# Attention with the mask added by a product with the identity, full-width sink tiles and a reordered period

**Trace summary.** One profiled execution on the slowest core, in us unless ns is written; L12 is line 12 of the kernel. 1 busy time (PEld: TensorE's weight loads), 2 busy tenths in 40 slices (PEclk: granted clock), 3 DMA queues, 4 the chain that ended last, 5 costly groups with the idle time before them and its releaser, 6 DMA issues.

```text
span 2766.1 us, 35048 instructions; the slowest of 8 cores (2758.6 to 2766.1 us)
## 1 busy us (share of the span) xinstructions
PE 2660.6 (96%) x13323; PEld 1235.9 (45%) x13472; DVE 751.1 (27%) x1464; ACT 536.4 (19%) x1013; POOL 156.4 (6%) x296
## 2 busy tenths in 40 slices
PE   6998888888999999999999999999999999999999
PEld 3544444444444444444444444444444444444444
DVE  4517777777444211111111011111111111101111
ACT  3425555555322200001111000000000011100000
POOL 0000000000000100000000000000000000000000
PEclk9999999999999999999999999999999999999999
DMA  8500010303644684444444667664444444446661
GB/s 214 161 7 16 17 24 9 54 1 78 153 159 167 163 150 77 76 77 76 77 77 76 137 130 144 137 129 85 76 77 77 76 77 76 77 77 137 127 124 55
DMA packets 72939, 257.61 MB, mean 93 GB/s; under 512 B 8388, under 2 KB 8900, under 8 KB 66244
## 3 DMA queue, kind: packets, MB, share of 16 engines
q0 software_dynamic: 43584, 159.40, 34.3%
q1 hardware_dynamic: 29192, 95.94, 10.3%
HBM read 376.95 MB, written 37.75 MB: 150 GB/s over the span
## 4 chain that ended last, share of the span: by engine, by line
PE 89%; DVE 3%; issue 3%; ACT 2%; DMA 2%; DVEq 0%; ACTq 0%; POOL 0%; POOLq 0%
PE pb L603 22%; PE pb L615 22%; PE pb L643 22%; PE pb L490 7%; PE pb L475 5%; PE pb L432 2%; PE pb L446 2%; PE pb L519 2%; DVE stats L713 2%; ACT ex L836 1%; PE pb L521 1%; DVE pb L711 1%; ACT q L819 1%; DMA wvt_sb<-wvt 1%; PE pb L507 1%
## 5 line engine op out<-in xcount | busy, mean ns | idle before, releaser
L603 PE MATMUL pb<-xn2T,wr 128*128 128x512 bf16 x2816 | 622.1, 379 | 1.1 <-DVE x L685 1.1
L615 PE MATMUL pb<-xn2T,wr 128*128 128x512 bf16 x2816 | 622.1, 379 | 0.0
L603 PEld LDWEIGHTS pb<-xn2T,wr 128*128 128x128 bf16 x2816 | 275.4, 98 | 333.6 <-issue 1.5
L615 PEld LDWEIGHTS pb<-xn2T,wr 128*128 128x128 bf16 x2816 | 275.6, 98 | 331.9
L893 ACT ACTIVATE silu<-pb,gs_sb 128x512 f32<-128x512 f32 x176 | 120.8, 687 | 1385.9 <-PE pb L603 1385.9
L643 PE MATMUL pb<-wr,h_a 128*128 128x512 bf16 x1510 | 331.1, 379 | 3.7 <-DVE h_b L755 2.4
L475 PE MATMUL pb<-xnT,wqb 128*128 128x512 bf16 x975 | 235.4, 380 | 55.7 <-ACT q L819 53.5
L643 PE MATMUL pb<-wr,h_b 128*128 128x512 bf16 x1248 | 275.9, 379 | 1.7
L643 PEld LDWEIGHTS pb<-wr,h_a 128*128 128x128 bf16 x1536 | 150.1, 98 | 183.7 <-issue 2.9
L755 DVE SCALAR_TENSOR_TENSOR h_a<-pb,us_sb,silu 128x512 bf16<-128x512 f32 x96 | 72.1, 751 | 587.8 <-PE pb L615 587.8
L490 PE MATMUL pb<-wot,ao 128*128 128x512 bf16 x997 | 223.9, 381 | 6.1 <-DMA wot<-wot 2.5
(11 more groups left out here) (67 smaller groups left out, 1451.7 us busy)
## 6 DMA issues: line engine op xcount, KB each, us to landing
wr<-gt POOLq DMA_DIRECT2D x88, 512.0 KB, 5.0
wr<-ut POOLq DMA_DIRECT2D x88, 512.0 KB, 5.0
wr<-dnt POOLq DMA_DIRECT2D x88, 512.0 KB, 5.0
xb<-xo SPq DMA_DIRECT2D x16, 1024.0 KB, 10.1
x<-xo SPq DMA_DIRECT2D x16, 1024.0 KB, 5.0
x1spill<-x SPq DMA_DIRECT2D x16, 1024.0 KB, 4.7
x1r<-x1spill SPq DMA_DIRECT2D x64, 256.0 KB, 14.5
out<-osb SPq DMA_DIRECT2D x64, 256.0 KB, 10.8
```

Source lines behind the costliest of these rows:

```text
L603: ins = e.matmul(ph(4 * (i % 2) + grp), lhsT=wring[w % NSLOT][:, 128 * dc:128 * dc + 128], rhs=xn2T[grp][:, :, dc, :], start=(dc == 0), st ...
L615: ins = e.matmul(ph(4 * (i % 2) + 2 + grp), lhsT=wring[(w + 1) % NSLOT][:, 128 * dc:128 * dc + 128], rhs=xn2T[grp][:, :, dc, :], start=(dc ...
```

**Timings so far.**

| | us |
|---|---|
| Time, median of 3 runs (lowest to highest) | 2913.22 (2767.79 to 3214.21) |
| The profiled execution: its own time | 2767.61 |
| The profiled execution: span of the slowest core | 2766.1 |

**Task.**

```python
def attn(x, wq, wk, wv, wo):                 # 16 query heads, 4 key heads, width 128
    q, k, v = (x @ wq.T), (x @ wk.T), (x @ wv.T)     # split into heads
    scores = einsum('bhtd,bhsd->bhts', q, k) / sqrt(128)
    mask = (k <= q) & ((k < 4) | (k >= q - 255))     # a window of 256 and 4 sinks
    attn = masked_softmax(scores, mask)
    return einsum('bhts,bhsd->bhtd', attn, v) @ wo.T

def ffn(x, gate_w, up_w, down_w, gate_s, up_s, down_s):   # 2048 -> 5632 -> 2048
    g, u = (x @ gate_w.T) * gate_s, (x @ up_w.T) * up_s
    return ((silu(g) * u) @ down_w.T) * down_s

x = x + attn(layernorm(x), ...)              # x: (4, 4096, 2048) float32
x = x + ffn(layernorm(x), ...)
```

**Change tried.** The scores of a head get three products in one accumulation: window keys, sink keys, and the mask as a product of the identity with the mask tile (256 of its columns for query tiles 3 to 15, all 388 for tiles 0 to 2). VectorE's addition goes. The 4 sink probabilities are transposed as a full tile of 128 columns and their product with the values contracts over 128 rows, the value rows beyond the sinks being set to zero once; heads with an odd number have their sinks ahead of the window, so that two heads lie side by side. The order of the work within a period changes on all three engines, and the fillers move by half a filler.

```diff
-        e.matmul(ph(j)[:, 0:384], lhsT=q, rhs=keys(kv, 128 * qi, 384), start=True, stop=True)
-        ins = e.matmul(ph(j)[:, 384:SC_N], lhsT=q, rhs=keys(kv, HALO + TOK, SINK),
-                       start=True, stop=True)
+        window, sinks = score_cols(j)
+        e.matmul(ph(j)[:, window], lhsT=q, rhs=keys(kv, 128 * qi, 384), start=True, stop=False)
+        e.matmul(ph(j)[:, sinks], lhsT=q, rhs=keys(kv, HALO + TOK, SINK), start=False, stop=False)
+        if qi < 3:
+            e.matmul(ph(j)[:, sinks], lhsT=idb, rhs=mkb[:, qi, 384:SC_N], start=False, stop=False)
+            ins = e.matmul(ph(j)[:, window], lhsT=idb, rhs=mkb[:, qi, 0:384], start=False, stop=True)
+        else:
+            ins = e.matmul(edges(ph(j)[:, window]), lhsT=idb,
+                           rhs=edges(mkb[:, 3, 0:384]), start=False, stop=True)
...
 # p_transposes
-            for s in range(3):
-                e.transpose(out=ptv[:, s, j, :], in_=prb[:, j, 128 * s:128 * s + 128], identity=idb)
-            ins = e.transpose(out=ptv[0:4, 3, j, :], in_=prb[:, j, 384:SC_N], identity=idb)
+            for s in range(4):
+                at = 384 + 4 * (j % 2) if s == 3 else 392 * (j % 2) + 128 * s
+                ins = e.transpose(out=ptv[:, s, j, :], in_=prb[:, h, at:at + 128], identity=idb)
 # p_times_v
-            for s in range(3):
-                e.matmul(ph(4), lhsT=values(kv, qi + s, 128), rhs=ptb[u % 2][:, s, :, :], ...)
-            e.matmul(ph(4), lhsT=values(kv, 18, 4), rhs=ptb[u % 2][0:4, 3, :, :], ...)
+            for s in range(4):
+                ins = e.matmul(ph(4), lhsT=values(kv, qi + s if s < 3 else 18),
+                               rhs=ptb[u % 2][:, s, :, :], start=(s == 0), stop=(s == 3))
...
 # TensorE's period
-        for c in range(LEAD):
+        for c in range(LEAD - 1):
             project_q(c, 0)
             project_q(c, 1)
+        project_q(LEAD - 1, 0)
         for p in range(UNITS):
             scores(p, 0)
-            filler(p, 0)
+            filler(p - 1, 1)
+            scores(p, 1)
             if p:
                 p_transposes(p - 1, 0)
                 p_transposes(p - 1, 1)
-            scores(p, 1)
-            filler(p, 1)
+            filler(p, 0)
             if p:
                 p_times_v(p - 1)
+        filler(UNITS - 1, 1)
...
 # VectorE: row_max loses its tensor_add, and the period is
+            if p < UNITS:
+                row_max(p, 0)
             if p:
                 normalise(p - 1, 1)
+            if p + LEAD > 64:
+                add_o(p + LEAD - 65)
             if p < UNITS:
-                row_max(p, 0)
+                row_max(p, 1)
             if p:
                 e.tensor_copy(ptb[(p - 1) % 2][:, :, 0:2, :], ptv[:, :, 0:2, :])
             if p < UNITS:
-                row_max(p, 1)
                 normalise(p, 0)
...
 # ScalarE's period
         for p in range(UNITS):
+            if p >= 2:
+                ao_out(p - 2)
+            if p + LEAD - 1 < 64:
+                q_out(p + LEAD - 1)
             exponents(p, 0)
             if p:
                 pt_out(p - 1)
             exponents(p, 1)
-            if p + LEAD < 64:
-                q_out(p + LEAD)
-            if p:
-                ao_out(p - 1)
+        ao_out(UNITS - 2)
```

More of the change, by code:

```diff
@@ L145, in build_nc @@
     exb = [sb(f"ex_{i}", 194976 + 3200 * i, [128, 4, 400], BF16) for i in range(2)]
-    prb = sb("pr", 201376, [128, 4, 400], BF16)
-    ptb = [sb(f"pt_{i}", 204576 + 4096 * i, [128, 4, 4, 128], BF16) for i in range(2)]
+    prb = sb("pr", 201376, [128, 2, 784], BF16)
+    ptb = [sb(f"pt_{i}", 204512 + 4096 * i, [128, 4, 4, 128], BF16) for i in range(2)]
     aob = [sb(f"ao_{kv}", off, [128, 4, TOK], BF16)
@@ L182, in build_nc, with pair, score_cols @@
     ptv = tps.rearrange("p (j s q) -> p s j q", s=4, j=4)
-    def pair(h, lo, hi):
-        return pbt[h].rearrange("p (j n) -> p j n", j=2)[:, :, lo:hi]
+    def pair(h, first, dims):
+        return bass.AP(pbt[h].tensor, first, [list(pbt[h].ap[0])] + dims)
+    def score_cols(j):
+        return (slice(4, SC_N), slice(0, 4)) if j % 2 else (slice(0, 384), slice(384, SC_N))
     def edges(ap):
-        return ap.rearrange("p j (s w) -> p j s w", s=3)[:, :, 0:3:2, :]
-    def mask_of(m, lo, hi):
-        return mkb[:, m, lo:hi].unsqueeze(1).to_broadcast([128, 2, hi - lo])
+        return ap.rearrange("p (s w) -> p s w", s=3)[:, 0:3:2, :]
     nc.const_aps.register(F32, 1.0 / D, cst_sb[:, 0:1])
@@ L216, in keys, with values @@
         return kvb[:, kv, lo:lo + n]
-    def values(kv, t, rows):
-        return kvb[0:rows, kv, VOFF + 128 * t:VOFF + 128 * t + 128]
+    def values(kv, t):
+        return kvb[:, kv, VOFF + 128 * t:VOFF + 128 * t + 128]
     def q_chunk(c):
@@ L289, in build_nc @@
     tp_done, xt_done = sem("tp_done"), sem("xt_done")
-    vp_done, v_done = sem("vp_done"), sem("v_done")
+    vp_done, v_done, vz_done = sem("vp_done"), sem("v_done"), sem("vz_done")
     kp_done, k_done = sem("kp_done"), sem("k_done")
@@ L294, in build_nc @@
     wo_ld = [sem(f"wo_ld{i}") for i in range(4)]
-    sc_done, mask_done, max_done, ex_done = (sem("sc_done"), sem("mask_done"),
-                                             sem("max_done"), sem("ex_done"))
+    sc_done, max_done, ex_done = sem("sc_done"), sem("max_done"), sem("ex_done")
     den_done, rec_done, pr_done = sem("den_done"), sem("rec_done"), sem("pr_done")
@@ L388, in gpsimd @@
     def gpsimd(e):
+        e.memset(kvb[:, :, VOFF + 128 * 18:KW], 0.0).then_inc(vz_done, 1)
         e.wait_ge(x_ld[0], 16)
@@ L500, in scores @@
                 e.wait_ge(v_done, NB)
+                e.wait_ge(mk_ld, 16)
             if u % 4 == 0 and h == 0:
@@ L506, in scores @@
                 q = q_set(u // 4)[:, j, 128 * (qi % 4):128 * (qi % 4) + 128]
-                e.matmul(ph(j)[:, 0:384], lhsT=q, rhs=keys(kv, 128 * qi, 384),
-                         start=True, stop=True)
-                ins = e.matmul(ph(j)[:, 384:SC_N], lhsT=q, rhs=keys(kv, HALO + TOK, SINK),
-                               start=True, stop=True)
+                window, sinks = score_cols(j)
+                e.matmul(ph(j)[:, window], lhsT=q, rhs=keys(kv, 128 * qi, 384),
+                         start=True, stop=False)
+                e.matmul(ph(j)[:, sinks], lhsT=q, rhs=keys(kv, HALO + TOK, SINK),
+                         start=False, stop=False)
+                if qi < 3:
+                    e.matmul(ph(j)[:, sinks], lhsT=idb, rhs=mkb[:, qi, 384:SC_N],
+                             start=False, stop=False)
+                    ins = e.matmul(ph(j)[:, window], lhsT=idb, rhs=mkb[:, qi, 0:384],
+                                   start=False, stop=True)
+                else:
+                    ins = e.matmul(edges(ph(j)[:, window]), lhsT=idb,
+                                   rhs=edges(mkb[:, 3, 0:384]), start=False, stop=True)
             ins.then_inc(sc_done, 1)
@@ L515, in p_transposes @@
                 e.wait_ge(pt_act if h else pt_dve, u)
+            e.wait_ge(pr_done, 4 * u + 2 * h + 2)
             for j in (2 * h, 2 * h + 1):
-                e.wait_ge(pr_done, 4 * u + j + 1)
-                for s in range(3):
[L519 to L522, removed]
+                for s in range(4):
+                    at = 384 + 4 * (j % 2) if s == 3 else 392 * (j % 2) + 128 * s
+                    ins = e.transpose(out=ptv[:, s, j, :], in_=prb[:, h, at:at + 128],
+                                      identity=idb)
             ins.then_inc(ptp_done, 1)
@@ L530, in p_times_v @@
                 e.wait_ge(ao_done, u)
-            for s in range(3):
[L532 to L535, removed]
+            for s in range(4):
+                ins = e.matmul(ph(4), lhsT=values(kv, qi + s if s < 3 else 18),
+                               rhs=ptb[u % 2][:, s, :, :], start=(s == 0), stop=(s == 3))
+            ins.then_inc(pv_done, 1)
         def filler(p, part):
@@ L542, in filler @@
                 project_o(f - 64, part)
-        for c in range(LEAD):
+        for c in range(LEAD - 1):
             project_q(c, 0)
             project_q(c, 1)
-        e.wait_ge(xt_done, NB)
+        project_q(LEAD - 1, 0)
         for p in range(UNITS):
             scores(p, 0)
-            filler(p, 0)
+            filler(p - 1, 1)
+            scores(p, 1)
             if p:
@@ L703, in row_max @@
         def row_max(u, h):
-            qi = u % NQI
             e.wait_ge(sc_done, 2 * u + h + 1)
[L706 to L714, removed]
+            e.reduce_max(s_max[u % 2][:, 2 * h:2 * h + 2], pair(h, 0, [[512, 2], [1, SC_N]]),
+                         AX.X, negate=True).then_inc(max_done, 1)
         def normalise(u, h):
@@ L725, in normalise @@
             for j in (2 * h, 2 * h + 1):
-                e.tensor_scalar_mul(prb[:, j, 0:SC_N], exb[k][:, j, 0:SC_N],
+                at = SC_N * (j % 2)
+                e.tensor_scalar_mul(prb[:, h, at:at + SC_N], exb[k][:, j, 0:SC_N],
```

(11 more changed lines are left out.)

**Estimate beforehand.** TensorE was taken to pace the 64 attention units: 7.95 - 0.88 - 0.86 + 0.6 = 6.8 us, 6.65 to 7.0 with VectorE's lateness. Saving 1.15 us x 64 = 74 us gives 2767 - 74 = 2693 us, range 2668 to 2725.

**Effect.** The edit saved 3.2% of the run time.

The changed kernel takes 2677.62 us (2677.24 to 2678.10, 4 runs). The ratio to the kernel before is 0.9675, 95% interval 0.9652 to 0.9698: 3.25% faster, 90 us. The median of before (2840.51 us over 4 runs) holds runs in which the cores of one die had a lower clock; every comparison here is with its other runs, at 2767 us, and the times of the experiments are medians over executions without it as well.

A forecast was written before the change was run, and what follows sets the result against it.

The forecast's parts named there:

- The paced part: The 64 attention units, 7.95 us apart and paced by TensorE: the only part to change, to 6.65 to 7.0 us.
- The wait for the bank of the query projection: Query projection waiting for ScalarE's copy of bank 5: 0.88 us per unit, expected gone through the new order.
- The narrow tiles: Sink transposes and value product on TensorE: full width saves 0.76 us per unit on transposes, 0.1 on the product.
- The mask products: Four added TensorE products per unit, 0.11 us each, identity loads up to 0.06: 0.45 to 0.7; twelve full-width units 0.3 more.
- The sum: TensorE's time per attention unit: 7.95 - 0.88 - 0.86 + 0.6 = 6.8 us, or slightly less.
- VectorE's lateness: VectorE's maximum and normalising before the transposes end at most 0.3 us late, added in part: 6.65 to 7.0 us per unit.
- The counter-case: Exponents behind query copy, then transposes, copies, value product in one chain: period 8.1 us, 2777 us; chances 0.22 within 2%, 0.04 slower.

**Why the prediction was right in direction and too small.**

The main cause of the 90 us is two things on TensorE's path. Full-width sink tiles are worth 46 us alone and 60 us beside the other two parts. The mask's move from VectorE to TensorE is worth 27 us alone, and 38 to 39 us beside full tiles, in either order. The two together, in the old order, give 84 us of the 90. The new order gives the last 5, and between 2 and 5 us in the three pairs of kernels that differ in it alone.

- **Direction and time.** Forecast was 2693 us in a range of 2668 to 2725, 74 us less than the 2767 us of the kernel before at full clock. It came to 2677.6 us, 90 us less. The paced part was named rightly: the distance between attention units fell from 7.95 to 6.61 us on average, and everything behind the units took the same time within about 1 us.
- **The wait for the bank of the query projection: the step that failed.** ScalarE must copy the one PSUM bank of this projection before the next projection can start. The prediction said that the new order takes that wait off TensorE's path, since scores and transposes then lie between two projections, and gave the additions that leave VectorE no part in it. The runs show the reverse. With the order alone put back, the time was 2682.6 us and this wait was 2.5 us in all instead of 51.5. With the mask alone put back on VectorE, and the new order kept, this wait stayed away (2.2 us), but TensorE waited at the transposes (38.7 us) and at the product with the values (9.8 us), and the time was 2716.3 us. What removes the wait is the addition's leaving: in the kernel before, the row from the last scores through addition, maximum and exponents to the end of the copy took 3.93 us, and without the addition of 0.70 us 3.22, which is as long as TensorE's work between the same two points. The wait's term came right in the sum only because the mask left VectorE in the same change; that part is luck. The new order alone, with narrow tiles and the mask on VectorE, was not run.
- **The size of that wait.** It was taken as 0.88 us per unit from the idle time in the trace. The trace counts idle time only from the modelled end of the last matmul. In the kernel before one scores product started at 556.48 us, a next one could have followed some 0.02 us later, the projection started at 557.38, and the trace calls 0.73 us of these 0.88 idle. About 0.15 us is missing at each of 61 waits, 9 us in all, so that 51.5 + 9 over 64 units is 0.95 us each. In most units the wait is 0.88 us by the starts, and longer in the others.
- **The narrow tiles.** Estimated at 0.86 us per unit from the distances between starts, 55 us. With narrow tiles put back alone the kernel took 59.6 us more, 0.93 per unit. The transposes were sized rightly (0.76, measured 0.78); the narrow product with the values was taken at 0.1 and costs 0.19 (1.06 us for the whole product before, 0.87 after), since the step into the narrow tile was left out. The Trainium skill says, in TensorEngine Tiling (Array Packing), Key Properties, that changing the tiling mode drains TensorE. The trace agrees, if a tile of 4 columns or 4 rows among full ones is such a change, which that section does not say: 0.09 us is lost at the change to a tile of 4 columns and 0.09 at the change back, while sixteen full transposes follow one another every 0.056 us.
- **The mask products.** Estimated at 0.45 to 0.7 us per unit, with up to 0.06 us for each load of the identity. The loads cost nothing that shows: a product of 256 columns holds TensorE 0.11 us, 0.44 per unit, and units with a full-width mask pay 0.74. Over 52 and 12 units this is 32 us, 0.50 per unit. Left out altogether, the mask gave back only 19 us, because in the second half of a period ScalarE's row of work is as long as TensorE's.
- **The sum.** 7.95 - 0.88 - 0.86 + 0.6 was 6.8 us, and a reserve of up to 0.3 us for VectorE's lateness went into the range of 6.65 to 7.0. With the measured sizes it is 7.95 - 0.95 - 0.93 + 0.50 = 6.57; the units came 6.61 us apart. So all three terms erred to the same side, by 0.07, 0.07 and 0.10 us per unit, and the lateness did not show: between 190 and 720 us TensorE waited for other engines 3 us. It waited 5.3 us for a weight load of the output projection, which the forecast did not have.
- **The counter-case.** The prediction named a chain from ScalarE's query copy through exponents, transposes and copies to the product with the values, and feared a period of 8.1 us from it. The chain is there, but it allows a period of 6.16 us, as the kernel without any mask shows, in which the product with the values waited for ScalarE's copy. The changed kernel's 6.40 us lie just where this chain begins to count.

**What to carry to other kernels.**

When the busiest engine waits, follow the wait back to the longest row of dependent operations, and shorten that row, even where the work goes to the busiest engine itself: here 32 us of extra products bought 39 us net. Here a change of order only moved the wait while the row was longer than the work that it could hide under; with the row cut, either order did. Tiles of 4 columns or 4 rows among full ones should be priced by the distance between starts, on both sides of the tile, and not by their own duration; padding them with zeros to full width was the cheaper form here. Before the next saving, look how far the second-longest row is behind: in the changed kernel, work taken from TensorE between the second half of the scores and the product with the values would buy nothing.

**What was not expected of the hardware.**

A product with the identity directly behind one with 4 moving columns holds TensorE 0.11 us for its 256 columns, the pace of the full transposes (0.056 us for 128), though a head's three products, each with a weight load of its own, take only 0.30 us together (553.26 to 553.56 in the timeline of the changed kernel). One narrow transpose among full ones costs 0.19 us more than a full one would (three and a narrow one take 0.41 us, four full ones 0.22), more than three full transposes (0.17 us). After TensorE had stood 5.3 us waiting for weights, its granted clock was 0.50 for the next 5.2 us, so the wait cost about 7 us and not 5.
